# Graph attention with residual and layer norm: rows turned two slots ahead, six places for gathered rows, 32 finished tiles kept in DRAM

## What was changed

From slot 52 on, tile s+2 is turned in slot s (two tiles in slot 52 itself), odd tiles into bank 6 and even ones into bank 0; the turned rows have three places for the k, v projection and eleven for the rest. q has one bank throughout, and the second bank of z is bank 7. There are six places for gathered rows instead of four, so the gathers run six slots ahead and four tiles are gathered ahead of slot -2. Finished rows have six places instead of 36: the rows of tiles 0 to 31 go to a DRAM array, and come back from slot 48 on through two places, two tiles in five slots, to be scattered beside the current tile. The flags of the segments are loaded into two places instead of one for all. ScalarE and VectorE split the weighted values earlier in their slots.

```diff
 RX, RY = 3, 5
-RIN = 4
+RIN = 6
 RQ, RK = 1, 2
-RD = 10
+RS, RD = 3, 11
 RSAME = 10
...
 RMV = 3
-RZ = 36
+RZ, RB = 6, 2
 LAG = 8
...
 PER_SLOT = 4
-SIGNALS = 12
 SCATTER_FROM = 48
-LATE = 11
 SLOTS_FIRST = 7
-FLAGS_FROM = 8
-MARKS_FROM = 40
+FLAGS_FROM = 2 * PER_SLOT
+MARKS_FROM = 10 * PER_SLOT
 BOTH = 60
+LEAD_FROM = 52
+BACK_PACE = 2
+STASH = SCATTER_FROM - LAG - 8
 AHEAD, AHEAD_FROM, AHEAD_STEP = 42, 50, 3
...
-assert RZ % SIGNALS == 0 and EDGE_GROUPS % FLAG_STEPS == 0 and ENTRIES % EB == 0 and EW <= P
+assert EDGE_GROUPS % FLAG_STEPS == 0 and ENTRIES % EB == 0 and EW <= P
...
     bounds = nc.dram_tensor("bounds", [ENTRIES, D], F32)
+    finished = nc.dram_tensor("finished", [STASH, P, D], F32)
     ahead = nc.dram_tensor("ahead", [AHEAD, P, 2 * D], F32)
...
         staged = rows_in[:, RIN:]
-        sd = [sb(f"sd{i}", [P, 2 + RD, D], F32R) for i in range(2)]
+        sd = [sb(f"sd{i}", [P, RS + RD, D], F32R) for i in range(2)]
         kv = sb("kv", [P, RK, 2 * H, HC])
...
         mv_part = [sb(f"mv_part{i}", [P, 2, D], F32R) for i in range(2)]
-        area = sb("area", [P, RV + RMV + 2 * EG + RZ, D])
+        area = sb("area", [P, RV + RMV + 2 * EG + RZ + RB, D])
         v, mv = area[:, 0:RV], area[:, RV:RV + RMV]
-        z_sb, zout = area[:, RV + RMV:RV + RMV + 2 * EG], area[:, RV + RMV + 2 * EG:]
+        z_sb, zout = area[:, RV + RMV:RV + RMV + 2 * EG], area[:, RV + RMV + 2 * EG:RV + RMV + 2 * EG + RZ]
+        back = area[:, RV + RMV + 2 * EG + RZ:]
         prod = sb("prod", [P, Q])
...
+        def turn_bank(t):
+            return bank[6 if t > LEAD_FROM and t % 2 else 0]
...
         def z_bank(t):
-            return bank[4 + t % 2 * 2 if t >= BOTH else 4][:, 0:D]
...
-        def q_bank(t):
-            return bank[3 + t % 2 * 4 if t >= BOTH else 3][:, 0:Q]
+            return bank[4 + t % 2 * 3 if t >= BOTH else 4][:, 0:D]
...
+        q_b = bank[3][:, 0:Q]
...
+        def turned_in(s):
...
+            return [s + 1] if s < LEAD_FROM else [s + 1, s + 2] if s == LEAD_FROM else [s + 2]
...
-        def scattered_by(s):
...
-            return max(0, min(s - LAG - 7, (s - SCATTER_FROM + 1) * 5 // 4, TILES))
...
+        def stashed_at(r):
+            return len(range(r, STASH, RZ))
...
+        def uses(t):
...
+            return len(range(t % RZ, t + 1, RZ)) - (0 if t < STASH else stashed_at(t % RZ))
...
+        def back_by(s):
+            return max(0, min((s - SCATTER_FROM + 1) * BACK_PACE // 5, STASH))
...
             def load_flags(n):
-                span = slice(n * EDGE_GROUPS // FLAG_STEPS * P, (n + 1) * EDGE_GROUPS // FLAG_STEPS * P)
+                span = slice(n * STEP * P, (n + 1) * STEP * P)
+                over(sp, flags_done, n - 1)
                 for j in range(EG):
-                    sp.dma_start(target_row[j:EG * H:EG, span],
+                    sp.dma_start(target[j:EG * H:EG, n % 2].rearrange("h g e -> h (g e)"),
                                  flag_rows[j, span].partition_broadcast(H)).then_inc(loaded_f[n], 16)
...
+            def put_rows(t):
+                if 0 <= t < STASH:
+                    sp.wait_ge(rows_ready, t + 1)
+                    sp.dma_start(finished.ap()[t], zout[:, t % RZ, :]).then_inc(put[t % RZ], 16)
...
+            def fetch_rows(n):
+                sp.wait_ge(put[n % RZ], uses(n) * 16)
+                over(sp, put_out[n % RB], n // RB * 16)
+                sp.dma_start(back[:, n % RB, :], finished.ap()[n]).then_inc(fetched[n % RB], 16)
...
                         node_pair(p)
+                put_rows(s - LAG - 8)
+                for n in range(back_by(s + 1), back_by(s + 2)):
+                    fetch_rows(n)
                 store_staged(s - 1)
...
+            def scatter_rows(t, rows, signal):
+                nc.gpsimd.indirect_dma_start(
+                    out=out, out_offset=bass.IndirectOffsetOnAxis(ap=where[:, t:t + 1], axis=0),
+                    in_=rows, in_offset=None, bounds_check=NP - 1, oob_is_err=False,
+                ).then_inc(signal, 16)
...
             def scatter(t):
-                if t == 0:
+                if not STASH <= t < TILES:
+                    return
+                if t == STASH:
                     for r in range(RY):
...
                 pool.wait_ge(rows_ready, t + 1)
-                over(pool, scattered[t % SIGNALS], t // SIGNALS * 16)
-                nc.gpsimd.indirect_dma_start(
-                    out=out, out_offset=bass.IndirectOffsetOnAxis(ap=where[:, t:t + 1], axis=0),
-                    in_=zout[:, t % RZ, :], in_offset=None, bounds_check=NP - 1, oob_is_err=False,
-                ).then_inc(scattered[t % SIGNALS], 16)
+                over(pool, scattered[t % RZ], (uses(t) - 1) * 16)
+                scatter_rows(t, zout[:, t % RZ, :], scattered[t % RZ])
...
+            def scatter_back(n):
+                pool.wait_ge(fetched[n % RB], (n // RB + 1) * 16)
+                scatter_rows(n, back[:, n % RB, :], put_out[n % RB])
...
                 gather(s + RIN)
-                for t in range(scattered_by(s - 1), scattered_by(s)):
-                    scatter(t)
+                scatter(s - LAG - 8)
+                for n in range(back_by(s - 1), back_by(s)):
+                    scatter_back(n)
                 for k in range(3):
...
                 act.wait_ge(turned, t + 1)
-                over(act, kv_mm, t - 1)
+                over(act, kv_mm, t - RS + 1)
                 over(act, z_mm, t - RD + 1)
-                src, dst = t % 2, 2 + t % RD
+                src, dst = t % RS, RS + t % RD
                 nc.scalar.copy(sd[0][:, src:dst + 1:dst - src, :],
-                               turn_b[:].rearrange("p (i d) -> p i d", i=2)).then_inc(high_ready, 1)
+                               turn_bank(t)[:].rearrange("p (i d) -> p i d", i=2)).then_inc(high_ready, 1)
...
                 if t >= RZ:
-                    act.wait_ge(scattered[t % SIGNALS], ((t - RZ) // SIGNALS + 1) * 16)
+                    act.wait_ge((put if t - RZ < STASH else scattered)[t % RZ], uses(t - RZ) * 16)
                 nc.scalar.activation(zout[:, t % RZ, :], z_sb[:, t % (2 * EG), :], ACT.Identity,
...
             def edge_slot(s):
-                high(s + 1)
+                for t in turned_in(s):
+                    high(t)
                 g = group_at(s, 5)
...
                         node_pair(p)
+                high_mv(s - 7)
                 square_z(s - LAG - 1)
...
                     high_e(s // 2 + 1)
-                high_mv(s - 7)
                 normalise(s - LAG - 7)
...
                 dve.wait_ge(high_ready, t + 1)
-                src, dst = t % 2, 2 + t % RD
+                src, dst = t % RS, RS + t % RD
                 hi, lo = (a[:, src:dst + 1:dst - src, :] for a in sd)
-                nc.vector.tensor_tensor(lo, turn_b[:].rearrange("p (i d) -> p i d", i=2), hi.bitcast(F32),
+                nc.vector.tensor_tensor(lo, turn_bank(t)[:].rearrange("p (i d) -> p i d", i=2), hi.bitcast(F32),
                                         ALU.subtract).then_inc(low_ready, 1)
...
                     over(dve, prod_ready, t - RQ + 1)
-                    nc.vector.tensor_tensor(q[:, t % RQ, :], q_bank(t), bias_q[:], ALU.add).then_inc(q_copied, 1)
+                    nc.vector.tensor_tensor(q[:, t % RQ, :], q_b, bias_q[:], ALU.add).then_inc(q_copied, 1)
...
                 scores(s - 1)
-                low(s + 1)
+                for t in turned_in(s):
+                    low(t)
                 if pair_at(s, 0) is not None:
...
                 compare(s)
+                low_mv(s - 7)
                 if s % 2:
...
                 take_z(s - LAG)
-                low_mv(s - 7)
                 offset_g = group_at(s, LAG + 6)
...
                 pe.wait_ge((gathered if ahead_of(t) is None else reloaded)[t % RIN], arrivals(t) * 32)
-                over(pe, low_ready, t)
+                if t == LEAD_FROM + 1:
+                    pe.wait_ge(biased, 2 * NODE_GROUPS)
+                over(pe, low_ready, t - 1 if t > LEAD_FROM + 1 else t)
                 for i in range(2):
                     for c in range(KC):
-                        ins = nc.tensor.transpose(turn_b[:, (i * KC + c) * P:(i * KC + c + 1) * P],
+                        ins = nc.tensor.transpose(turn_bank(t)[:, (i * KC + c) * P:(i * KC + c + 1) * P],
                                                   rows_in[:, t % RIN, i, c * P:(c + 1) * P], ident[:])
...
                 over(pe, z_copied, t - 1 if t > BOTH else t)
-                product(z_bank(t), [a[:, 2 + t % RD, :] for a in sd], w_s, True, False)
+                product(z_bank(t), [a[:, RS + t % RD, :] for a in sd], w_s, True, False)
                 pe.wait_ge(same_ready, t + 1)
...
                 over(pe, kv_copied, t - 1)
-                product(kv_b[t % 2][:], [a[:, t % 2, :] for a in sd], w_kv, True, False)
+                product(kv_b[t % 2][:], [a[:, t % RS, :] for a in sd], w_kv, True, False)
```

(47 more changed lines are left out.)

## The program it belongs to

```python
# x: (50000, 256) f32; src, dst: (25000,), dst sorted; edge_attr: (25000, 256); H, C = 8, 32
q, k, v = ((x @ W + b).reshape(n, H, C) for W, b in ((Wq, bq), (Wk, bk), (Wv, bv)))
e = (edge_attr @ We).reshape(-1, H, C)
kj = k[src] + e
alpha = einsum('ehc,ehc->eh', q[dst], kj) / sqrt(C)
ea = exp(alpha - segment_max(alpha, dst)[dst])
alpha = ea / (segment_sum(ea, dst)[dst] + 1e-16)
msg = (v[src] + e) * alpha[:, :, None]
out = segment_sum(msg, dst).reshape(n, H * C) + (x @ Ws + bs)
result = layernorm(x + out)          # over the 256 columns, eps 1e-5
```

## Baseline

| | before |
|---|---|
| median time, us | 1256.13 |
| time of the profiled execution, us | 1257.11 |
| span of the profile, us | 1255.3 |
| TensorE busy, us | 1207.7 (96%) |
| VectorE busy, us | 1072.1 (85%) |
| ScalarE busy, us | 747.9 (60%) |
| GpSimd busy, us | 858.8 (68%) |
| mean granted TensorE clock of full speed | 0.987 |
| read from and written to HBM, MB | 156.05 and 88.78 |

### One profiled run, no edit

The page is one execution under the profiler, slowest core; times in us unless marked ns, Lnnn a source line. Parts: engine busy times, 40 slices in busy tenths (PEclk is TensorE's granted clock), DMA queues, the critical chain, the costliest instruction groups (busy, mean ns, idle before and its releaser), DMA issues. The chain is left out here.

```text
span 1255.3 us, 26960 instructions
## 1 busy us (share of the span) xinstructions
PE 1207.7 (96%) x7651; PEld 1096.8 (87%) x7651; DVE 1072.1 (85%) x3333; ACT 747.9 (60%) x2263; POOL 858.8 (68%) x748
## 2 busy tenths in 40 slices
PE   7799999999999999999999999999999999999983
PEld 6588888888888988889999999999999899999872
DVE  4789887887878878799999999999999999999983
ACT  2544455556555555566666666666666566666661
POOL 1566766566556656556877878778787687877864
PEclk9899999999999999999999999999999999999996
DMA  5799878878878887843334444444444434444311
GB/s 200 275 295 318 312 281 282 274 268 277 277 274 284 269 278 265 280 169 105 119 116 139 125 124 137 133 141 145 124 142 141 132 124 150 143 129 137 114 61 41
DMA packets 106715, 238.57 MB, mean 190 GB/s; under 512 B 24597, under 2 KB 39113, under 8 KB 106568
## 3 DMA queue, kind: packets, MB, share of 16 engines
q1 hardware_dynamic: 78152, 167.50, 39.6%
q0 software_dynamic: 28416, 69.35, 17.6%
HBM read 156.05 MB, written 88.78 MB: 195 GB/s over the span
## 5 line engine op out<-in xcount | busy, mean ns | idle before, releaser
L533 POOL DMA_INDIRECT rows_in<-xrows_dram,slot x308 | 372.5, 1210 | 85.1 <-issue 82.2
L1138 PE MATMUL bank<-w_y,xT 128*128 128x256 f32 x1568 | 372.2, 383 | 17.4 <-DVEq L753 9.1
L1138 PEld LDWEIGHTS bank<-w_y,xT 128*128 128x128 f32 x1568 | 287.8, 192 | 52.5 <-issue 9.3
L1158 PE MATMUL bank<-w_kv,sd 128*128 128x512 f32 x1176 | 309.8, 399 | 0.0
L561 POOL DMA_INDIRECT out_dram<-area,where x196 | 217.6, 1110 | 61.4 <-issue 56.2
L627 ACT ACTIVATE square<-y 128x256 f32<-128x256 f32 x392 | 159.7, 409 | 166.8 <-DVE var L834 104.3
L1158 PEld LDWEIGHTS bank<-w_kv,sd 128*128 128x128 f32 x1176 | 210.7, 188 | 35.4
L637 ACT CAST sd<-bank 128x512 fp32r<-128x512 f32 x196 | 115.2, 588 | 159.8 <-PE bank L1150 159.8
L1158 PE MATMUL bank<-w_s,sd 128*128 128x256 f32 x1176 | 190.7, 297 | 0.4 <-DVE area L983 0.4
L524 POOL TENSOR_TENSOR rstd<-var,half 128x4 f32<-128x4 f32 x98 | 116.2, 1186 | 108.0 <-DVE var L834 106.4
L826 DVE TENSOR_TENSOR y<-bank,bias_s 128x512 f32<-128x512 f32 x196 | 134.2, 685 | 63.4 <-PE bank L1138 63.0
(11 more groups left out here) (123 smaller groups left out, 1751.4 us busy)
## 6 DMA issues: line engine op xcount, KB each, us to landing
xT<-xt_dram SPq DMA_DIRECT2D x98, 512.0 KB, 4.5
out_dram<-y SPq DMA_DIRECT2D x98, 512.0 KB, 4.0
eT<-et_dram SPq DMA_DIRECT2D x98, 256.0 KB
dst_all<-dst_row_dram SPq DMA_DIRECT2D x49, 256.0 KB
ahead<-rows_in SPq DMA_DIRECT2D x42, 256.0 KB, 4.6
rows_in<-ahead SPq DMA_DIRECT2D x84, 128.0 KB, 2.7
rows_in<-xrows_dram,slot POOLq DMA_INDIRECT x392, 3.6
out_dram<-area,where POOLq DMA_INDIRECT x196
```

The source lines that it names most:

```text
L533: nc.gpsimd.indirect_dma_start(out=rows_in[:, t % RIN, i, :], out_offset=None, in_=xrows, in_offset=bass.IndirectOffsetOnAxis(ap=slot[:, t ...
L1138: ins = nc.tensor.matmul(node_bank(p)[:, i * D:(i + 1) * D], xT[:, u % RX, c, 2 * b + i, :], w_y[:, c, :], start=(c == 0), stop=(c == KC - 1))
L1158: ins = nc.tensor.matmul(to, rows[a][:, c * P:(c + 1) * P], weights[b][:, c, :], start=(first and n == 0), stop=(last and n == len(terms) ...
```

## Forecast, written ahead of the run

The prediction took TensorE to set the time from about 60 to 1,200 us. It summed 1256.1 + 3 (start) - 2.5 (middle) - 1.5 (tail) to about 1255 us, range 1249.5 to 1260.5.

## Measured

Run time went up by 0.78%.

The changed kernel takes 1265.7 us in the median of 8 runs (1264.53 to 1267.48) against 1256.03 us (1254.77 to 1257.12) for the kernel before: ratio 1.0078, 95% interval 1.0067 to 1.0089. It is slower by about 9.7 us, and outside the predicted range of 1249.5 to 1260.5 us. The profiled execution took 1267.09 us, its span is 1265.3 us (before 1255.3), with a mean granted clock of 0.981 (before 0.987).

What follows compares the result with a forecast made beforehand.

Steps and rivals of the forecast that it cites:

- 3 us at the start: Before slot -2: ten gathers instead of six hold back two roots 5 us, TensorE stops 2 to 4 us; 3 us added.
- 2.5 us in the middle: Middle of the kernel: the new order takes away TensorE waits and wins back some 2 to 3 us; 2.5 us taken off.
- 1.5 us in the tail: Last tiles: splitting weighted values ahead of take_z takes a VectorE step of about 0.4 us out; 1 to 2 us gained.
- listed waits on weighted values and scores: Whole run: TensorE waits 3.8 us on weighted values and 3.2 us on scores, mostly in single late moments and the tail.
- the pace of the scatters: After slot 48: scatters stay 196, at 1.4 a slot instead of 1.25; GpSimd has room, 157.8 of 200 us.
- The forecast's way to a slower kernel: Full 5 us lost at start, single q bank and six finished-row places undo middle gains: about 1260 us; slower: 0.25.

## Review

### Why the prediction was wrong

The forecast was 1255 us, no change that matters; measured were 1265.7 us against 1256.03 us. The main cause is ten gathers instead of six on GpSimd ahead of two small steps that VectorE and then TensorE wait for at the start: with two tiles gathered there instead of four, the kernel took 1.0024 instead of 1.0078 times the kernel before. TensorE does set the time from 60 to 1,200 us, as the forecast said, so a stop there lengthens the whole. The forecast added 3 us at the start and took off 2.5 us in the middle and 1.5 us in the tail. The first term missed in size, and the last one in sign.

**The main cause: the gathers at the start, mechanism right, size too small.** The forecast took 3 us (2 to 4) for the roots of the node rows' norm, which GpSimd makes only after ten gathers instead of six. The chain was as told: roots at 57.62 instead of 52.64 us, a wait of 5.36 us on VectorE, a stop of 3.90 us on TensorE. What it left out is the granted clock, which fell to 0.50, one of its two levels (1.2 GHz of 2.4), after that stop: 16 matmuls took 6.67 us instead of 3.62. So the stop itself lay inside the forecast's 2 to 4 us, and the missing term is the 3.05 us at half clock behind it. The first k, v projection came 6.21 us later than before. With two tiles instead of four gathered ahead of slot -2, and all else of the change left, it came 7.66 us earlier than in the changed kernel, 0.83 us of which lie ahead of the first gather. How long the half clock lasts is chance in part: in the changed kernel with the same ten gathers and only the order of two later VectorE steps put back, a stop of 4.06 us cost 1.76 us of half clock behind it and not 3.05. The Trainium skill (TensorE: Matmul & The Clock Gate, Part 1: The HAM clock gate) states the two levels and that an idle engine falls to the lower one. The trace agrees: after the stop the granted clock is 0.50, and the same 16 matmuls take 1.84 times as long.

**The split of the weighted values before take_z: wrong in sign.** take_z is the VectorE step that empties the bank of z, the sum over a tile. The forecast counted 1.5 us gained in the chain of the last tiles. The early split lost 2.3 to 2.7 us there and another 3.0 us between tiles 44 and 66. VectorE takes its work in order. Where z still has one bank, take_z frees that bank for the next product of TensorE, and the 0.33 us of the split ahead of it went straight into TensorE's wait at tiles 50, 54, 58, 62 and 66, behind slots in which the low part of e stands ahead of take_z too. That is 1.7 us; the other 1.3 us came in one step at tile 45, where TensorE waits for several steps of VectorE, and were not taken apart. At the end the split has to wait 0.47 us for ScalarE's high part; take_z used to fill that time and now stands behind the wait. TensorE was busy 2.91 us of a 5 us stretch there (3.16 us in the like stretch before the change), and in all three kernels with the early split the clock falls to 0.50 between 10 and 11 us after the last projection, in the three without it after 14 us or later. Half clock made 16 small matmuls take 2.78 us instead of 1.52, which is about half of the loss; that the thinner work is what tips the clock is argued and not shown. Moved alone into the kernel before, the split reproduces both: 3.03 us between tiles 42 and 66, 2.3 us from the last projection to the last scatter, and 1.0022 times the time. Moved back in the changed kernel, it gives both back: 0.0 us between tiles 42 and 72, 2.6 us less at the end, and 1.0041 instead of 1.0078. That is less than the 5.6 us of the two places together, since the gain near tile 149 shrank by 1.4 us in that run. The Trainium skill (TensorE: Matmul & The Clock Gate, the table at its head) calls VectorE's queue strict FIFO; the trace agrees, with take_z held behind a wait of 0.47 us although its product had ended.

**The gains in the middle: 3.2 us against 2.5, with luck in it.** The forecast took its 2.5 us from 7.0 us of listed waits on weighted values and scores, but 4.7 us of these come after the last projection; between 60 and 1,200 us the kernel before has 2.3 us of them, in one stop near tile 149. That place gave 1.7 us. The stops there shrank only from 2.6 to 2.1 us; the rest is that the clock fell to 0.50 for some 3 us before the change and stayed at 1.00 after it. Which part of the change brings this was not isolated; with both losses undone the same place gave 0.9 us, and with the split alone put back 0.3 us. Another 1.5 us came between tiles 186 and 195, where the kernel before waited once for gathered rows (0.51 us). Of these, 1.0 us is not the change's: the kernel before with the early split alone gained it there too, with four places for gathered rows. The last 0.5 us is work drawn forward: two tiles are turned in slot 52, which costs 0.44 us there, and none in slot 194.

**The single bank of q, the rows through DRAM and the pace of the scatters cost nothing in sum between tiles 0 and 195.** With both losses undone the distance to the kernel before goes from -1.5 us at tile 0 to -3.8 us at tile 195. It rises only at tile 52, by 0.44 us, for the tile turned early, and at tile 150, by 0.55 us, behind a larger gain. The single bank of q shows once, as a wait of 1.6 to 1.7 us near tile 149, where the kernel before stopped 2.3 us for the scores. The forecast's way to a slower kernel, 1260 us, had the gains of the middle undone by the single bank and the six places of finished rows; they were not.

**Sum, in the traces:** +6.2 (start) +3.0 (slots 44 to 66) -1.7 -1.5 (middle and late) +2.3 (split at the end) +1.8 (after the last scatter) = +10.1, against 10.0 us between the spans. The two causes add: undone one at a time they take 0.0054 and 0.0037 off the ratio, and together 0.0089. With both undone the kernel takes 0.9989 times the time before (0.9977 to 1.0000), so the rest of the change is worth 0 to 3 us. The 1.5 us by which that kernel is ahead at tile 0 in its trace are not a gain of the change: 0.6 us lie ahead of the first gather and 0.7 us in when the clock came back, and two kernels with the same code there, the one before and the one with the early split alone, also differ by 0.8 us and 0.5 us in these two.

### What to carry to other kernels

A deeper prefetch lengthens the queue in front of the small steps that share its engine: bring the extra depth in after the start, where that engine has slack, as in the kernel that gathered two tiles ahead at first and added the other two in slots 10 and 11. Before moving a step earlier on an in-order engine, ask what it waits for and what stands behind it: a step that frees the only bank of another engine should not stand behind one that waits. Price a stop of TensorE by the clock after it too; here 3.9 us of stop cost almost 7, and 4.1 us of stop cost 5.8 in another kernel with the same start.

### What was not expected of the hardware

The clock fell in the tail without one long stop: in the 5 us ahead of the fall TensorE was busy 2.91 us, its longest wait there 1.46 us. With take_z ahead of the split, in the changed kernel, it was busy 3.43 us in the like 5 us and the clock stayed up some 4 us longer; in the kernel before it was busy 3.16 us, with a wait of 1.49 us, and the clock stayed up some 12 us longer. No run isolates what makes it fall.

A stop short of the start's also changed the clock. Near tile 149 the kernel before stopped 2.30 us and ran at 0.50 behind it; the changed kernel stopped 1.72 us at the same place and stayed at 1.00.

From the last scatter's issue to the end the kernel took 8.4 us in all four kernels with the changed structure and 6.6 us in both with the old one. The order of VectorE's steps and the start of the gathers do not touch it. No run isolated which part of the change adds these 1.8 us, so that stays open.
